# A fused adaLN block with 16-head attention: passes three pairs apart instead of four, maxima sent pair by pair, side tasks in other places, a tail in halves

## The chip, the cores and the metric

One NeuronCore of a Trainium2 chip. The metric is the device time of one execution in microseconds (us), the median of the runs. The engines are TensorE (PE, matrix products and transposes, its weight loads are shown apart as PEld), VectorE (DVE), ScalarE (ACT), GpSimd (POOL) and SyncE (SP), whose queue issues all DMAs of this kernel. Each engine runs its own list in order and waits on semaphores.

## The reference

```python
x = L0_attn_x                                     # (4, 512, 128) float32
mod = (_silu(L0_c) @ L0_wmod).reshape(4, 6, 1, -1)
sa, ca, ga, sb, cb, gb = (mod[:, i] for i in range(6))
ga = (2 * (ga >= 0) - 1) * jnp.maximum(jnp.abs(ga), 0.25)     # gb alike
h = _layernorm(x) * (1 + ca) + sa
# 16 heads of 8; ALiBi bias -|i-j| * 2**(-8h/16), causal mask, softmax
x = x + ga * attention(h, Wq, Wk, Wv, Wo)
h = _layernorm(x) * (1 + cb) + sb
# scores = h @ gate_w.T over 8 experts; chosen = argmax; expert e's 128x128 matrix
x = x + gb * (h + expert[chosen](h))
```

## The kernel before, in words

There are B = 4 batches of T = 512 positions, D = 128 features, 16 heads. Two heads make a pair; the 32 pairs (8 a batch) are the steps of the main loop, g, and each has three places, k = 0, 1, 2. Everything that an engine does is hung on a place (g, k); the tables at the head of the function say which. g % 8 is written below as the place's first number: "(5, 1)" is the second place of the sixth pair of each batch.

**Two passes.** Pass A of pair g computes scores with queries on the partitions (L646, bank a_bank, three banks) and DVE takes the maximum of each row, with the causal mask added (L1006, two heads a place; tiles of 512, of 384 and 128, and of 256 keys). Pass B of pair g - LAG, LAG = 4, computes the scores again with keys on the partitions (L656, b_bank, two banks), where the negative maxima are two more rows of q_stack, so ACT only has to take the exponential (L837, into probs). POOL zeroes the diagonal blocks (L492). PE multiplies the probs of four heads (a quad, two pairs) with the values (L695, into v_bank, in three value steps, at every second place), and ACT copies them to headsT.

**Maxima.** Behind each second pair DVE splits the maxima of four heads into two bf16 parts, neg_max (L1018, L1019). In the next pair but one place later, the task maxima transposes them (L530), ACT copies them to maxT (L818), and SP issues four DMAs of 2 KB into q_stack (L432). Pass B of an even pair waits for them in ready_b.

**Stacks.** q_stack and k_stack, two of each, hold for a whole batch the bf16 parts of queries and keys by rows. For the batches 1 to 3: query and key (L566, L568) in (2, 2) and (3, 2), ACT's proj and parts, POOL's split, then SP's store_parts into DRAM (L369, at (3, 2) for q and (4, 2) for k, three DMAs of 384, 256 and 128 KB) and fetch_parts (L385, at (4, 0) for q and (5, 0) for k, two DMAs of 384 KB, which wait until the store has landed). Pass A of the next batch's first pair waits in ready_a for all four. Batch 0's first two pairs are placed by matmuls instead (L727).

**Side tasks.** Everything else that needs a bank of its own goes through the one bank side, in the order of the places (SIDE, and SIDE_LAST behind pair 31): norm1, query, key, value, heads_back (heads turned back; DVE divides by the sums, L962, L964), attn, outproj (L589), norm2, gate (L594), expert_back, maxima. A norm is begin_stats and begin_root on DVE (L901 to L923), newton_steps on POOL, and end_norm on DVE (L948, normed).

**Experts.** For the batches 0 to 2, DVE (L1074) or POOL (L507) masks h2T by the chosen expert, from a broadcast of the one-hot rows through DRAM (chosen, 1 MB, L422), and PE adds up eight products (feeds, L541). The last batch computes all eight experts (L778) and DVE picks (L1121), then adds (L1125, final).

**Idle matmuls.** keep_clock (L604) multiplies zeros: 10 at the start, 4 and 3 around the first norm, 1 or 2 in each place of pairs 1 to 3, 2 in the tail.

**SP's order at a place**: store_parts, fetch_parts, one-hot store, chosen, then the DMAs of the tasks. At the start it issues x of batch 0, c, ident, wmod, the weights, place, the constant rows, causal, identb, x of batch 1, then batch 0's store and fetch, the remaining weights (ew_in 512 KB), the constant rows of the second stacks, and x of batches 2 and 3 (512 KB, L400).

Of the kernel before, what the change touches and what calls it, by code (L numbers as in the profile page):

```python
# [31 lines left out]
def adaln_block(nc, x, wqT, wkT, wvT, woT, gwT, ewT, cT, wmod, qrows, krows, place, ident, identb, causal,  # L32
# [45 lines left out]
    SIDE = {(0, 0): [("norm2", 2)], (0, 2): [("gate", 2)], (1, 2): [("norm1", -1)], (2, 0): [("expert_back", 3)],  # L78
            (2, 2): [("query", -1)], (3, 2): [("key", -1)], (5, 0): [("value", -1)], (5, 2): [("attn", 1)],
            (6, 0): [("outproj", 1)]}  # L80

    SIDE_LAST = {(8 * B, 0): [("norm2", B - 2)], (8 * B, 2): [("gate", B - 2)], (8 * B + 2, 0): [("expert_back", B - 3)],
                 (8 * B + 2, 2): [("ew_rows", 0)], (8 * B + 5, 2): [("attn", B - 1)],
                 (8 * B + 6, 1): [("outproj", B - 1)], (8 * B + 8, 0): [("norm2", B - 1)],
                 (8 * B + 8, 1): [("gate", B - 1)]}
# [88 lines left out]
    NORMS = [("norm1", 0)]  # L174
    for g in range(LAST):
        for k in range(3):
            if batch_at(N1_ROOT, g, k, 1) is not None:
                NORMS.append(("norm1", g // 8 + 1))
            if batch_at(N2_ROOT, g, k, -1, B - 1) is not None:
                NORMS.append(("norm2", g // 8 - 1))  # L180
    NORMS.append(("norm2", B - 1))

# [1018 lines left out]
```

## Time and profile before

| | us |
|---|---|
| runs before | 241.48 and 241.96, median 241.72 |
| the profiled execution, time | 240.74 |
| the profiled execution, span | 239.0 |
| PE, DVE, ACT, POOL busy | 194.6, 187.0, 135.8, 87.9 |
| mean granted TensorE clock, share of full | 0.986 |

The span is from the first to the last instruction on the engines; 1.7 us of the profiled execution's time lie around it.

### The profile page before, as it was taken

The page shows a single profiled execution, that of the slowest core. Times are in us where ns is not written, and L with a number is a line of the kernel's source. Part 1 is how long each engine was busy: PE and PEld are TensorE (multiplying, and loading weights), DVE is VectorE, ACT ScalarE, POOL GpSimd, SP SyncE. Part 2 cuts the span into 40 slices and gives each one's busy share as a digit, 9 for nine tenths or more (in the row PEclk, how much of TensorE's full clock was granted, in tenths as well). Part 3 has the DMA queues.
Part 4 walks back from the last instruction along what each step waited for, and adds up shares of the span by engine and source line. Part 5 has one row for each costly group of instructions (what it writes and reads, how often), then busy time and mean ns, then how long its engine had stood idle before and what let it go on. Part 6 is the DMA issues. An engine that isn't in the chain of part 4 may idle for free.

```text
span 239.0 us, 6207 instructions
## 1 busy us (share of the span) xinstructions
PE 194.6 (81%) x2093; PEld 107.5 (45%) x2093; DVE 187.0 (78%) x794; ACT 135.8 (57%) x271; POOL 87.9 (37%) x174
## 2 busy tenths in 40 slices
PE   7976697748767878749689999888899988989793
PEld 2732332424344355426344554465445535545393
DVE  3648989947997877999979969989998971375675
ACT  8126045737658786838686656786765768741200
POOL 0000308622442892255139924622523472220000
PEclk9999999989999999999999999999999998899999
DMA  5939992867000285800403963006000000600011
GB/s 150 179 92 323 241 156 112 139 162 122 4 1 6 96 157 153 132 0 4 177 5 134 204 145 53 1 5 221 4 4 0 4 1 4 222 4 0 0 47 44
DMA packets 16656, 20.98 MB, mean 88 GB/s; under 512 B 1881, under 2 KB 13553, under 8 KB 16113
## 3 DMA queue, kind: packets, MB, share of 16 engines
q1 hardware_dynamic: 16624, 20.59, 36.1%
q8 instruction: 17, 0.28, 0.5%
q14 instruction: 15, 0.11, 0.2%
HBM read 13.08 MB, written 7.36 MB: 86 GB/s over the span
## 4 chain that ended last, share of the span: by engine, by line
PE 50%; DVE 20%; issue 11%; ACT 10%; DMA 5%; SPq 2%; POOL 1%; DVEq 0%
PE v_bank L695 10%; DVE scored L1006 9%; PE e_bank L541 7%; PE b_bank L656 6%; PE side L530 6%; ACT probs L837 6%; PE a_bank L646 3%; DVE normed L948 3%; DMA q_stack<-maxT 2%; PE side L566 2%; PE side L589 2%; PE side L594 2%; DMA wmod_sb<-wmod 2%; DVE maxima L1006 2%; PE side L571 1%
## 5 line engine op out<-in xcount | busy, mean ns | idle before, releaser
L1006 DVE CUSTOM_DVE_ANT_0 scored<-a_bank,causal_sb 128x512 bf16<-128x512 f32 (+3 forms) x256 | 111.6, 487 | 18.8 <-PE a_bank L646 17.9
L837 ACT ACTIVATE probs<-b_bank 128x512 f32<-128x512 f32 x178 | 85.0, 523 | 32.4 <-PE b_bank L656 30.8
L656 PE MATMUL b_bank<-q_stack,k_stack 63*128 63x128 bf16 (+2 forms) x414 | 54.1, 243 | 21.7 <-ACT probs L837 10.2
L492 POOL TENSOR_SCALAR_AFFINE_SELECT probs<-probs 128x512 f32<-128x512 f32 x64 | 40.4, 657 | 63.2 <-ACT probs L837 63.2
L646 PE MATMUL a_bank<-k_stack,q_stack 54*128 54x512 bf16 (+3 forms) x256 | 58.0, 305 | 4.4 <-DVE maxima L1006 3.5
L656 PEld LDWEIGHTS b_bank<-q_stack,k_stack 63*128 63x128 bf16 (+1 forms) x414 | 24.6, 94 | 56.8 <-ACT probs L837 35.8
L695 PE MATMUL v_bank<-probs,v_aug 128*32 128x128 f32 (+2 forms) x896 | 45.8, 330 | 0.0
L695 PEld LDWEIGHTS v_bank<-probs,v_aug 128*32 128x32 f32 x896 | 23.3, 111 | 17.9 <-issue 11.7
L541 PE MATMUL e_bank<-masked,ew_sb 128*128 128x512 f32 x48 | 25.0, 617 | 0.0
L646 PEld LDWEIGHTS a_bank<-k_stack,q_stack 54*128 54x128 bf16 x256 | 18.4, 94 | 11.2 <-DVE maxima L1006 6.7
L1006 DVE DVE_READ_ACCUMULATOR2_ANT maxima<- 128x1 f32 x256 | 21.2, 83 | 0.0
L462 POOL TENSOR_TENSOR newton<-rstd 128x4 f32<-128x4 f32 x18 | 3.6, 198 | 32.0 <-DVE rstd L923 31.0
L1074 DVE TENSOR_TENSOR masked<-h2T,chosen 128x512 f32<-128x512 f32 x18 | 14.3, 825 | 0.0
L530 PE MATMUL side<-ident_sb,headsT 128*128 128x128 f32 x64 | 10.7, 291 | 3.2 <-ACT headsT L869 2.8
L474 POOL TENSOR_TENSOR parts<-proj,parts 128x512 bf16<-128x512 f32 x6 | 6.9, 1155 | 16.9 <-ACT parts L806 16.9
L818 ACT ACTIVATE maxT<-side 8x512 bf16<-8x512 bf16 x16 | 9.3, 582 | 5.9 <-PE side L530 5.5
L869 ACT ACTIVATE headsT<-v_bank 128x512 f32<-128x512 f32 x16 | 9.6, 602 | 3.6 <-PE v_bank L695 3.5
L530 PEld LDWEIGHTS side<-ident_sb,headsT 128*128 128x128 f32 x64 | 7.0, 145 | 7.1 <-issue 6.2
L530 PE MATMUL side<-ident_sb,normed 128*128 128x128 f32 x32 | 5.5, 300 | 5.7 <-DVE normed L948 5.7
L792 ACT ACTIVATE hT<-side,mod_sb 128x512 f32<-128x512 f32 x4 | 3.1, 777 | 11.2 <-PE side L530 11.2
L604 PE MATMUL v_bank<-idle_sb 128*128 128x512 bf16 x19 | 8.4, 603 | 1.2 <-POOL idle_sb L478 1.2
L541 PEld LDWEIGHTS e_bank<-masked,ew_sb 128*128 128x128 f32 x48 | 7.5, 189 | 3.6 <-issue 2.7
(130 smaller groups left out, 245.4 us busy)
## 6 DMA issues: line engine op xcount, KB each, us to landing
parts_scratch<-parts SPq DMA_DIRECT2D x8, 384.0 KB, 2.5
chosen<-onehot_scratch SPq DMA_DIRECT2D x3, 1024.0 KB, 4.8
q_stack<-parts_scratch SPq DMA_DIRECT2D x6, 384.0 KB, 6.0
k_stack<-parts_scratch SPq DMA_DIRECT2D x6, 384.0 KB, 6.0
parts_scratch<-parts SPq DMA_DIRECT2D x8, 256.0 KB, 2.8
parts_scratch<-parts SPq DMA_DIRECT2D x8, 128.0 KB, 2.6
q_stack<-maxT SPq DMA_DIRECT2D x64, 2.0 KB
out<-result SPq DMA_DIRECT2D x3, 256.0 KB, 3.5
```

What stands on the lines that cost most here:

```text
L492: nc.gpsimd.affine_select(out=diag, in_=diag, compare_op=ALU.is_ge, fill=0.0, base=0, pattern=[[0, TT], [1, 128]], channel_multiplier=-1)\
L530: last = nc.tensor.transpose(dst[:, 128 * t:128 * t + 128], src(t), idn)
L541: nc.tensor.matmul(e_bank[:, :], ew_sb[:, e, :], masked[:, e, :], start=(e == 0), stop=(e == E - 1)).then_inc(experts_fed, 1)
L604: nc.tensor.matmul(bank[:, :], idle_sb[:, 0:128], idle_sb[:, :], start=True, stop=True)
L646: return nc.tensor.matmul(a_bank[(6 * g + 2 * k + h) % AB][:, at:at + keys], q_stack[b % 2][lo:lo + R_MAX, q0:q0 + 128], k_stack[b % 2][lo ...
L656: return nc.tensor.matmul(bank_of_b(6 * g + 2 * k + h)[:, at:at + cols], k_stack[b % 2][lo:hi, k0:k0 + 128], q_stack[b % 2][lo:hi, q0:q0 + ...
L695: last = nc.tensor.matmul(v_bank[32 * c:32 * c + 32, 128 * qt:128 * qt + cols], v_aug[:, b % 2, kt, 4 * quad + c, :], probs[:, u % 2, c, a ...
L818: ins = nc.scalar.activation(maxT[:, n % 2, :], side[0:8, 0:256].bitcast(bf16), ACT.Copy)
L837: nc.scalar.activation(probs[:, u % 2, 2 * (g % 2) + par, P_AT[k]:P_AT[k] + WIDTH[k]], bank_of_b(n)[:, 0:WIDTH[k]], ACT.Exp).then_inc(b_em ...
L869: nc.scalar.activation(headsT[:, :], v_bank[:, :], ACT.Copy).then_inc(v_emptied, 1)
L1006: last = nc.vector.tensor_tensor_reduce(out=scored[:, n % 4, at:at + keys], in0=a_bank[n % AB][:, at:at + keys], in1=causal_sb[:, T - keys:T],
L1074: nc.vector.tensor_tensor(masked[:, e, :], h2T[:, b % 2, :], chosen[:, e, :], ALU.mult)\
```

## The change

1. LAG is 3. Maxima are split, transposed, copied (four rows of maxT) and sent (two DMAs of 2 KB) for each pair: pair g's in (g + 1, 1) where g is even and in (g + 1, 2) where it is odd. Pass B of every pair waits for its own.
2. Side tasks other than heads_back and maxima stand in odd pairs: expert_back (1, 0), norm1 (1, 2), query (3, 0), key (3, 2), attn (5, 0), outproj (5, 2), value (7, 0), norm2 (7, 2). ACT evacuates norm1 in (2, 0) and key in (4, 0). The gate product goes to e_bank, in (0, 1), with its choice on DVE there.
3. STORE is at (4, 0) and (5, 2), FETCH at (5, 1) and (6, 2), and fetch_parts comes behind the place's tasks on SP. Feeds and masks have new places; one mask more of a batch is POOL's.
4. The norms between the first and the last are ended by ACT (normalise, two tiles in each of two places) with scale and shift; POOL computes the shift (minus_mean, two more instructions). Batch 1's statistics and root stand ahead of the query's split of batch 0, its x is loaded ahead of place, and wmod ahead of ident.
5. Idle matmuls: none ahead of the first norm's transposes (4 before), one behind (3), in the places of pairs 1 and 2 only, none in the tail.
6. Behind the last pair the tail is written out: heads, attn, output product, normed, h2T and gate go in halves of two tiles on banks of their own, batch 2's eight feeds stand in their waits, and the last expert is picked in two halves.

The diff, cut to its core:

```diff
-    FILL_START, FILL_NORM, FILL_AFTER, FILL_PLACE, FILL_TASK = 10, 4, {"norm1": 3, "key": 2}, 2, 1
-    FILL_BACK = 2
-    LAG = 4
+    FILL_START, FILL_NORM, FILL_AFTER, FILL_PLACE, FILL_TASK = 10, 0, {"norm1": 1, "key": 2}, 2, 1
+    LAG = 3
...
+    SIDE = {(1, 0): [("expert_back", 3)], (1, 2): [("norm1", -1)], (3, 0): [("query", -1)], (3, 2): [("key", -1)],
+            (5, 0): [("attn", 1)], (5, 2): [("outproj", 1)], (7, 0): [("value", -1)], (7, 2): [("norm2", 1)]}
+    SIDE_LAST = {(8 * B + 1, 0): [("expert_back", B - 3)], (8 * B + 1, 2): [("ew_rows", 0)]}
+    GATE, ONEHOT, CHOSEN = (0, 1), (1, 0), (1, 2)
+    LATER = {"norm1": (2, 0), "key": (4, 0)}
+    FEED = {(4, 1): [0], (5, 0): [1], (5, 2): [2], (6, 1): [3, 4], (6, 2): [5], (7, 0): [6], (7, 1): [7]}
+    MASK_DVE = {(3, 0): [0], (3, 2): [2], (4, 0): [3], (4, 2): [4]}
+    MASK_POOL = {(3, 0): [1], (5, 0): [5, 6], (6, 0): [7]}
+    FEED_LAST = {}
+    FEED_HEADS, FEED_DIVIDE, FEED_ATTN, FEED_NORM = 0, 1, 2, range(3, 8)
+    MASK_LAST_DVE, MASK_LAST_POOL = {(2, 2): [0, 2], (3, 1): [4, 6, 7]}, {(2, 2): [1, 3], (3, 0): [5]}
...
-    N1_STATS, N1_ROOT, N1_END = (7, 0), (0, 0), (1, 0)
-    N2_STATS, N2_ROOT, N2_END = (6, 1), (6, 2), (7, 2)
-    STORE, FETCH = {(3, 2): 0, (4, 2): 1}, {(4, 0): 0, (5, 0): 1}
-    LAST = 8 * B + 9
+    N1_STATS, N1_ROOT, N1_END = (7, 0), (0, 0), [(1, 0), (1, 1)]
+    N2_STATS, N2_ROOT, N2_END = (6, 0), (6, 1), [(7, 0), (7, 1)]
+    STORE, FETCH = {(4, 0): 0, (5, 2): 1}, {(5, 1): 0, (6, 2): 1}
+    LAST = 8 * B + LAG + 2
...
-        if g % 2 == 0 and k == 1 and 0 <= g // 2 - 1 < NP // 2:
-            found.append(("maxima", g // 2 - 1))
+        if (g % 2, k) in ((1, 1), (0, 2)) and 1 <= g <= NP:
+            found.append(("maxima", g - 1))
...
-                        for c in range(4):
-                            pair = (4 * n + c) // 2 % PAIRS
-                            at = R_HALF * (c % 2) + R_MAX
-                            dst = q_stack[n // QUADS % 2][at:at + 2, pair * T:(pair + 1) * T]
-                            sp.dma_start(dst, maxT[2 * c:2 * c + 2, n % 2, :]).then_inc(max_rows[n % 2], 16)
+                        b, pair = divmod(n, PAIRS)
+                        for par in range(2):
+                            at = R_HALF * par + R_MAX
+                            dst = q_stack[b % 2][at:at + 2, pair * T:(pair + 1) * T]
+                            sp.dma_start(dst, maxT[2 * par:2 * par + 2, n % 2, :]).then_inc(max_rows[n % 2], 16)
...
+                if 0 <= g // 8 + 1 < B and g >= 0 and (g % 8, k) in FETCH:
+                    fetch_parts(g // 8 + 1, FETCH[g % 8, k])
...
-                if k == 0 and g % 2 == 0:
-                    pe.wait_ge(max_rows[g // 2 % 2], 64 * (g // 4 + 1))
+                if k == 0 and h == 0:
+                    pe.wait_ge(max_rows[g % 2], 32 * (g // 2 + 1))
...
+            feed_expert(FEED_HEADS, B - 2)
+            dve, act = emptied(len(USES))
+            pe.wait_ge(side_by_dve, dve)
+            pe.wait_ge(side_by_act, act)
+            pe.wait_ge(b_emptied, 6 * NP)
+            for half in range(2):
+                pe.wait_ge(last_heads, half + 1)
+                half_turned(HEADS_BANKS, lambda t: headsT[:, 128 * t:128 * t + 128], half, last_heads_turned)
+            feed_expert(FEED_DIVIDE, B - 2)
+            for half in range(2):
+                pe.wait_ge(last_attn, half + 1)
+                half_turned(ATTN_BANKS, lambda t: attn[:, t, :], half, last_attn_turned)
...
+            def normalise(n, src, half):
+                act.wait_ge(rstd_ready, n)
+                act.wait_ge(side_filled, USE[NORMS[n - 1]] + 1)
+                for t in (2 * half, 2 * half + 1):
+                    last = nc.scalar.activation(normed[:, t, :], src[:, t, :], ACT.Identity, bias=shift[:, t:t + 1],
+                                                scale=rstd[:, t:t + 1])
+                if half:
+                    last.then_inc(norm_done, 1)
...
-                if g % 2 == 1 and k == 2:
+                if k == 2:
                     dve.wait_ge(a_emptied, 6 * (g + 1))
...
+            dve.wait_ge(loaded_x1, 16)
+            begin_stats(x_sb[:, 1, :, :])
+            begin_root(1)
```

## Rows read from the trace of the kernel before

**Rows 1.** Busy us, share of the span and instructions of each engine
```profile
PE 194.6 (81%) x2093; PEld 107.5 (45%) x2093; DVE 187.0 (78%) x794; ACT 135.8 (57%) x271; POOL 87.9 (37%) x174
```
**Rows 2.** Windows: from:to, us, PE, PEld, DVE, ACT, POOL busy, clock, DMA, GB/s
```profile
0.00:20.69 20.69, 16.83 (x55) 8.48 (x55) 10.95 (x48) 9.11 (x11) 0.83 (x6) 1.00 0.70 173
20.69:39.43 18.74, 15.10 (x81) 5.88 (x80) 17.26 (x83) 5.59 (x10) 5.79 (x15) 1.00 0.85 174
39.43:51.08 11.65, 6.08 (x72) 3.41 (x72) 7.81 (x37) 6.82 (x16) 6.20 (x8) 1.00 0.87 201
51.08:56.09 5.01, 4.06 (x45) 1.91 (x42) 3.55 (x17) 3.28 (x8) 1.64 (x3) 0.66 0.62 111
...
61.22:87.61 26.39, 19.31 (x266) 10.24 (x266) 22.33 (x100) 19.02 (x41) 15.99 (x31) 1.00 0.16 47
87.61:106.62 19.01, 13.82 (x198) 8.65 (x194) 16.72 (x76) 12.39 (x25) 8.45 (x23) 1.00 0.57 108
106.62:134.65 28.03, 24.03 (x288) 12.72 (x288) 25.70 (x109) 19.21 (x41) 15.92 (x26) 1.00 0.29 88
134.65:153.57 18.92, 17.76 (x207) 9.89 (x204) 16.06 (x73) 12.61 (x26) 9.82 (x23) 1.00 0.48 98
153.57:195.10 41.53, 38.51 (x478) 21.06 (x478) 38.21 (x169) 28.11 (x59) 16.53 (x31) 1.00 0.10 34
195.10:211.77 16.67, 13.94 (x186) 8.20 (x190) 5.23 (x16) 13.27 (x29) 5.05 (x8) 0.90 0.25 83
211.77:239.02 27.25, 20.96 (x166) 14.72 (x158) 18.21 (x51) 2.66 (x4) 0.00 (x0) 1.00 0.07 20
```
**Rows 3.** Waits between 46 and 52 us: in total, times, longest
```profile
PEld b_bank L656 <- DMA q_stack<-maxT: 3.2, 1, 3.2
```
**Rows 4.** Timeline of SP's queue: start, us, what it issues, how many
```profile
28.33 0.42 SPq L400 DMA_DIRECT2D x_sb<-x  x1
...
42.69 0.84 SPq L385 DMA_DIRECT2D q_stack<-parts_scratch  x2
43.58 2.42 SPq L432 DMA_DIRECT2D q_stack<-maxT  x4
46.05 1.47 SPq L369 DMA_DIRECT2D parts_scratch<-parts  x3
52.15 0.83 SPq L385 DMA_DIRECT2D k_stack<-parts_scratch  x2
...
64.10 2.38 SPq L432 DMA_DIRECT2D q_stack<-maxT  x4
...
130.76 0.85 SPq L385 DMA_DIRECT2D q_stack<-parts_scratch  x2
...
139.71 0.84 SPq L385 DMA_DIRECT2D k_stack<-parts_scratch  x2
```
**Rows 5.** Landing of the q fetch at 42.7, the k fetch at 52.1, L400
```profile
DMA to landing us min/median/max: 5.0/6.1/7.2
...
DMA to landing us min/median/max: 4.9/5.9/6.9
...
DMA to landing us min/median/max: 8.4/8.4/8.4
```
**Rows 6.** Timeline at the start, DVE's norm and PE's idle matmuls
```profile
7.67 1.11 DVE L948 TENSOR_SCALAR normed<-x_sb,meanvar,rstd 128x128 f32<-128x128 f32 x4
...
8.63 1.87 PE L604 MATMUL v_bank<-idle_sb 128*128 128x512 bf16 x4
```
**Rows 7.** Groups of instructions: count, busy, mean ns, idle before
```profile
L818 ACT ACTIVATE maxT<-side 8x512 bf16<-8x512 bf16 x16 | 9.3, 582 | 5.9 <-PE side L530 5.5
...
L948 DVE TENSOR_SCALAR normed<-x_sb,meanvar,rstd 128x128 f32<-128x128 f32 x16 | 5.4, 400 | 0.0
...
L1018 DVE TENSOR_SCALAR neg_max<-maxima 128x16 bf16<-128x16 f32 x16 | 3.8, 235 | 0.6
```
**Rows 8.** Timeline of DVE behind the last exponential
```profile
211.40 4.90 DVE L1074 TENSOR_TENSOR masked<-h2T,chosen 128x512 f32<-128x512 f32 x8
```

More of the change, by code:

```diff
@@ L75, in adaln_block @@
     P_AT = [0, 512, 1024]
[L78 to L85, printed above, removed]
@@ L171, in by_act @@
         return emptied(USE[name, n] + 1)[1]
[L174 to L181, printed above, removed]
+    NORMS = [("norm1", 0), ("norm1", 1)] + [root_at(g, k) for g in range(LAST) for k in range(3) if root_at(g, k)] \
+        + [("norm2", B - 1)]
     ctx = ExitStack()
@@ L531, in turned, with gate @@
                 return last
+            def gate(bank, n):
+                for t in range(TT):
+                    last = nc.tensor.matmul(bank[:, E * t:E * t + E], h2T[:, n % 2, 128 * t:128 * t + 128],
+                                            gw_sb[:, :], start=True, stop=True)
+                return last
             def feed_expert(e, b):
@@ L590, in task @@
                                                 wo_gated[:, n, :], start=True, stop=True)
-                if name == "gate":
-                    pe.wait_ge(side_by_act, by_act("norm2", n))
-                    for t in range(TT):
-                        last = nc.tensor.matmul(side[:, E * t:E * t + E], h2T[:, n % 2, 128 * t:128 * t + 128],
-                                                gw_sb[:, :], start=True, stop=True)
                 if name == "expert_back":
@@ new lines, in _ @@
+            for half in range(2):
+                pe.wait_ge(last_normed, half + 1)
+                half_turned(ATTN_BANKS, lambda t: normed[:, t, :], half, last_normed_turned)
+            pe.wait_ge(e_emptied, B - 1)
+            turned(v_bank, lambda t: backT[:, 128 * t:128 * t + 128], ident_sb[:, :]).then_inc(back_filled, 1)
+            for half in range(2):
+                pe.wait_ge(last_h2T, half + 1)
+                for t in (2 * half, 2 * half + 1):
+                    last = nc.tensor.matmul(side[:, E * t:E * t + E], h2T[:, (B - 1) % 2, 128 * t:128 * t + 128],
+                                            gw_sb[:, :], start=True, stop=True)
@@ L779, in _ @@
+            last.then_inc(last_gate, 1)
+            for n, (e, first, end, bank) in enumerate(PIECES):
+                if bank is v_bank:
+                    pe.wait_ge(back_added, 1)
+                if bank is side:
+                    pe.wait_ge(onehot_ready, B)
+                if n == E:
+                    pe.wait_ge(selected, 1)
+                for t in range(first, end):
+                    last = nc.tensor.matmul(bank[:, 128 * t:128 * t + 128],
                                             h2T[:, (B - 1) % 2, 128 * t:128 * t + 128], ew_gated[:, e, :],
@@ L851, in _ @@
                 .then_inc(mod_copied, 1)
+            before = []
             for g, k in PLACES:
@@ L875, in _ @@
                         .then_inc(e_emptied, 1)
+                before = feeds(g, k)
                 if batch_at(ONEHOT, g, k, -2, B - 1) is not None:
```

283 lines of the change are left out of this document (165 added, 118 removed).

## The prediction

> **What bounds the kernel now.** I read the busy shares first [rows 1]: TensorE (PE) is busy 81% and VectorE (DVE) 78%, so no engine is the bound all the time. Then I cut the span where pair 0, 4, 6, 7, 8, 13, 16, 21 and 24 begin on DVE, where the second pass of pair 28 begins on ScalarE (ACT), and where its last exponential ends [rows 2]. What to see there: pairs 0 to 3 have the first pass alone (18.74 us, 4.7 a pair, DVE busy 92%); from pair 4 to 31 both passes run, and 155.7 us go to 28 pairs, 5.6 each; the last four pairs have only the second pass left (16.67 us); then 27.25 us of tail. In pairs 21 to 31 PE is busy 93 to 94% of the time, in pairs 16 to 20 DVE 92%, elsewhere neither: there hand-overs count.
>
> One stretch stands out. In 39.43 to 51.08 PE works 6.08 of 11.65 us. The waits [rows 3] give a wait of 3.2 us of PE for the transfer of maxT into q_stack, and the stretch after it has the granted clock at 0.66 on the mean: the clock fell to the 1.2 GHz level after those idle 3 us, and that pair took 5.01 us. SP's queue [rows 4] shows why the wait: the four maxT copies of 2 KB were issued at 43.58 to 46.0, right behind two q_stack fetches of 384 KB (42.69, the second landing 7.2 us after its issue, at 50.2) [rows 5]. PE went on at about 50.5. A small copy lands when the bulk that was issued ahead of it has landed.
>
> The same rows give the chain by which the next batch's stacks are loaded. From the issue of the q fetch at 42.69 to the issue of the k fetch at 52.15 are 9.5 us, although the store of k's parts was issued from 46.05 on (it landed behind the q fetch, and the k fetch waits for it); the k fetch's second half lands 0.4 + 6.9 us later [rows 5], at 59.4. In all 16.7 us. For the third batch, 130.76 to 139.71 to about 147: 16.3 us. Pair 8 began at 61.22 and its PE work shortly before, so even now the first of these chains ends only 1.4 us ahead of its use.
>
> **The change part by part.**
>
> *Start.* Of the idle matmuls around the first norm, seven of 512 columns become one; each takes 0.43 us (4 in 1.87 with the last one's drain, the fourth begun at 9.9 [rows 6]), which is the 1.2 GHz level. The four ahead of the transposes end at 10.3 but the transposes could go when normed is done (at 8.8 [rows 6]), so 1.5 us; of the other three, two stand before the query product (12.42) which then starts right after hT: 0.2. I take 1.7 us. The statistics and the root of batch 1, some 1.8 us of DVE, move in front of the query's remainder, where DVE stands idle from the gates (about 10.8) to ACT's first parts: free. Pair 0 then starts at 20.7 - 1.7 = 19.0. Bounds: 0.5 us (a key product at 1.2 GHz: 0.9 more) to 2.0.
>
> *Pairs 0 to 2.* At the old rate of 4.7 us [rows 2] pair 3 would begin 14.1 us after pair 0, less 0.6 us, the net of the normed that leaves DVE in pair 1 and of two more splits: at 32.5. But the distance is now three pairs, so pair 3 also begins pair 0's second pass, and that needs pair 0's maxima in q_stack. Their copies can be issued at about 27.5, behind the load of x for batches 2 and 3 (issued at 28.33 with 8.4 us to landing [rows 4, 5]: lands at 36.7, now 35.0). By the rule read off above PE starts at 35.3 and DVE at 35.9. Before, four pairs' distance hid this. Over 3 us idle again, so the slow clock again, as in pair 6 [rows 2]. Pair 3 has the query and key products in it: 5.3 us; pair 4, 4.5. Pair 5 begins at 45.7.
>
> *Pairs 5 to 7, the heart of it.* The q fetch moves from (4, 0) to (5, 1), and there behind the wait for pair 4's maxima; the k store moves from (4, 2) to (5, 2), so it is queued behind the q fetch as before, and the k fetch to (6, 2). The maxima of pair 4 are on SP some 3 us after their pair begins (in pair 8, begun at 61.22, the first copy was issued at 64.10 [rows 4]), two copies of 0.6 us follow, and the fetch goes at +4.2. With 16.7 us of chain PE can begin pair 8 at +20.9 minus 0.4, DVE at +20.9: 66.6. Pairs 5 to 7 need only about 13 us of work (17.8 before [rows 2], less the 3.3 of waiting and 1 of slow clock). So 7.5 us with all engines idle, against 61.22 before: 5.4 later. Bounds: 2 us later (no wait at pair 3), 6.5 later (startup gain lost).
>
> *The same at pairs 13 and 21.* (5, 1) of a later batch comes 4.9 us after the pair begins (attention's transposes ahead of it), at pair 21 5.7 (a feed too). 4.9 + 17.0 and 5.7 + 16.3 are 21.8 and 22.0 us for three pairs; rows 2 have 19.01 and 18.92: +2.8 and +3.1. What the other edits save in these pairs is covered by this wait.
>
> *The other pairs.* Per batch four more maxima tasks. A split is two DVE instructions of 0.2 us, each with a wait after it: about 0.4. PE's four transposes take 0.32 of issue, maxT on ACT 0.58 [rows 7]. So 1.5 us more on DVE, 1.3 on PE, 2.3 on ACT. The norms' subtract and scale leave DVE (4 x 0.40, twice a batch: 3.2 us [rows 7]) for ACT, half a norm in each of two places, behind its exponentials: by ACT's 128-column work, no row of before shows it, between 0.2 and 0.6 each; I take 0.3, so 2.4 a batch. One mask of a batch goes from DVE to GpSimd (POOL): 0.8 less. Where DVE is the bound, in pairs 8 to 12 and 16 to 20, I take 1.5 and 0.2 us off (in the second stretch choose now sits in pair 16 with heads and the root); where PE is, in pairs 24 to 31, 1.6 on: the transposes, and three feeds of 1.05 us that now stand in one pair. Together nothing. Bounds: -5 and +6.
>
> *Behind pair 31.* The second pass ends three pairs later, not four. The four took 16.67 us, with a stretch of slow clock and norm2 and gate in them. Three at ACT's 2.8 us of exponentials, one headsT, and a hand-over, 3.5 each: 10.5. So 6.2 less. Bounds: 4 to 7.
>
> *Tail, 27.25 us.* By halves two engines work at once: heads, attn, output product, h2T. Before, DVE reached the last inv_sum at 216.2, 4.4 us after the last exponential, after eight masks in one piece of 4.90 us [rows 8]. Now there are five on DVE (3.1 us), but the broadcast for them is issued only in pair 33, lands 1.6 us after the last exponential, and DVE comes to the heads at +4.8. The halves give back those 0.4 up to normed, then 1.3 us up to the gate, and a last expert in two halves lets final and its copy start 0.6 sooner: 1.9 us less. Bounds: 0.5 to 4.
>
> *A rule of the skill.* The row shows the 2 KB copy landing at about 50.5, behind 768 KB that landed at 50.2 [rows 4, 5]. The Trainium skill, DMA: Bandwidth & Descriptors, section Queues, rings and completion order, says that a copy of few partitions runs on only as many of the 16 rings, that each ring is consumed in order, and that completion over all is not first in, first out. By that, a small copy could overtake bulk that is late on other rings; the trace shows none of it here.
>
> **Sum**, on the profiled execution (span 239.0, time 240.7): +5.4 to pair 8, -1.5, +2.8, -0.2, +3.1, +1.6, -6.2, -1.9 = +3.1. Span 242.1, time 243.8. The runs shown have a median of 241.7, 1.0 above the profiled one, so this is 0.9 to 1.3% slower; I forecast 244.0. A measurement of this kernel can tell about 2% from no change: under 236.9 or over 246.6.
>
> **Rivals.**
> *The transfers don't bind* (the other side: faster). Small copies overtake bulk and the k store overtakes the q fetch. Then the wait at pair 3 (3.4 us, and 0.8 of slow clock) goes, and each chain is only the two fetches in a row, 7.5 + 7.3 = 14.8 us, 1.9 less three times: 243.8 - 9.9 = 234. It decides as soon as the k fetch is issued before the q fetch has landed. Against it: the k stores before, issued from 46.05, landed only just before 52.15, behind the q fetch [rows 4]. For it: the copies of maxT have no landing of their own in the trace.
> *Only the first wait is absent*: the queue has drained when pair 0's maxima come. 243.8 - 4.2 = 239.6. Against it: the 8.4 us of x.
> *The transfers bind and ACT becomes late too.* It does 4.7 us more a batch, in order ahead of exponentials for which PE has two banks. If ten of the sixteen new maxT copies, those outside the waits, show in full, 5.8 us: 249.6. For it: with two banks, PE stands for every exponential that comes late. Against: ACT is busy only 65 to 72% from pair 8 to pair 31 [rows 2].
> *The clock.* If without the idle matmuls the 2.4 GHz level comes later, 1 to 2 us of start are lost: 245.5. It is inside the forecast's range.
>
> **How the numbers follow.** Forecast 0.52 (own range 240 to 248, with the clock rival), transfers don't bind 0.16, only the first absent 0.12, ACT late too 0.20. Under 236.9: nearly all of the first rival, 0.15. Over 246.6: the ACT rival and 0.08 of the forecast, 0.28. Within: 0.57. The unknown ends (dense pairs -5 to +6, pair 8, tail) add up by root of squares to some 6 us; the range is 235 to 250.
>
> **What would show it.** Pair 0's first max near 19.0. A wait of PE for maxT of about 3 us at 32 to 35. Pair 8 starting near 66, with some 7 us in which all engines are idle and the last thing to land is the k fetch; shorter such gaps before pairs 16 and 24. In the last stretches, second pass over 10 to 11 us after pair 31's start plus one pair, and a tail of 25 us. If pair 8 begins before 62, or the k fetch is issued less than 9 us after the q fetch, the heart of this is wrong; if the dense pairs average above 5.8 us without waits for transfers, the ACT rival is right.

## The result, and the profile after

The changed kernel takes 261.09 us (median), the kernel before beside it 240.52: 1.0906 times as long, 95% interval 1.0848 to 1.0963. The forecast was 244.0 with a range of 235 to 250: the side was right, the size was not, by 11 us over the end of the range. Some executions of each kernel are over 1.5% longer than its fastest one; the medians include them and the ratios do not. The profiled execution took 261.09, with a span of 259.4 and a mean granted clock of 0.908; before it was 239.0 and 0.986.

The page of the changed kernel: the span, the busy shares that answer to [rows 1], and the granted clock in 40 slices of 6.5 us.

```profile
span 259.4 us, 6429 instructions
...
PE 200.6 (77%) x2144; PEld 114.7 (44%) x2144; DVE 186.1 (72%) x801; ACT 151.0 (58%) x314; POOL 97.4 (38%) x191
...
PEclk9689959798589999975699999979999999997999
```

The engines do little more work than before, PE 6.0 us more and DVE 0.9 less, in 20.4 us more of time. So the loss is idle time and slow clock, and the last line shows the second: seven groups of slices at 5 to 7 tenths. The first lies in the start, five lie at waits of PE (pairs 3, 8, 16 and 24, tail), and one, at 45.7 to 49.1 us, in pair 4, behind no long wait.

The windows of the changed kernel, cut where pairs 0, 3, 5, 7, 8, 13, 16, 21 and 24 begin on DVE, where the second pass of pair 29 begins, and behind its last exponential (columns as in [rows 2]).

```profile
0.00:19.12 19.12, 14.57 (x49) 6.66 (x49) 12.52 (x59) 9.04 (x11) 4.88 (x20) 0.82 0.67 186
19.12:36.09 16.97, 10.89 (x68) 4.96 (x67) 11.26 (x55) 6.04 (x12) 0.00 (x0) 0.88 0.97 192
36.09:48.87 12.78, 10.06 (x76) 4.28 (x73) 8.79 (x37) 8.40 (x19) 8.83 (x10) 0.77 0.16 62
48.87:57.39 8.52, 7.20 (x116) 4.05 (x113) 8.03 (x38) 6.95 (x15) 3.77 (x7) 0.98 0.39 76
57.39:69.95 12.56, 3.92 (x53) 2.89 (x50) 4.60 (x22) 3.82 (x10) 1.65 (x3) 0.71 0.70 141
69.95:97.00 27.05, 22.39 (x306) 12.46 (x303) 22.17 (x103) 21.64 (x47) 15.59 (x32) 0.94 0.09 32
97.00:119.41 22.41, 13.90 (x181) 9.06 (x178) 15.11 (x72) 13.71 (x31) 8.59 (x24) 0.88 0.54 108
119.41:151.72 32.31, 27.68 (x325) 15.99 (x323) 26.74 (x112) 23.16 (x51) 17.65 (x31) 0.87 0.16 59
151.72:172.99 21.27, 18.21 (x188) 9.86 (x186) 14.56 (x69) 13.19 (x29) 10.30 (x24) 0.98 0.56 114
172.99:217.79 44.80, 40.51 (x522) 22.94 (x519) 38.07 (x174) 31.84 (x68) 17.70 (x34) 0.97 0.10 32
217.79:229.34 11.55, 9.39 (x139) 5.79 (x132) 3.96 (x11) 9.97 (x23) 3.68 (x6) 1.00 0.30 104
229.34:259.36 30.02, 21.86 (x164) 15.74 (x156) 20.30 (x52) 3.19 (x8) 4.78 (x3) 0.94 0.08 23
```

Read beside [rows 2], each stretch against the one that answers to it, this gives the whole of the longer span, 20.3 us:

| stretch | before | after | difference | forecast | missed by |
|---|---|---|---|---|---|
| up to pair 8 | 61.22 | 69.95 | +8.7 | +5.4 | +3.3 |
| pairs 8 to 12 | 26.39 | 27.05 | +0.7 | -1.5 | +2.2 |
| pairs 13 to 15 | 19.01 | 22.41 | +3.4 | +2.8 | +0.6 |
| pairs 16 to 20 | 28.03 | 32.31 | +4.3 | -0.2 | +4.5 |
| pairs 21 to 23 | 18.92 | 21.27 | +2.4 | +3.1 | -0.7 |
| pairs 24 to 31 | 41.53 | 44.80 | +3.3 | +1.6 | +1.7 |
| second pass alone | 16.67 | 11.55 | -5.1 | -6.2 | +1.1 |
| tail | 27.25 | 30.02 | +2.8 | -1.9 | +4.7 |

Waits of PE over the whole changed kernel: in total, times, longest.

```profile
PE b_bank L665 <- DMA k_stack<-parts_scratch: 8.5, 1, 8.5
...
PE b_bank L665 <- DMA q_stack<-maxT: 3.9, 1, 3.9
PE a_bank L780 <- DVE attn L1190: 3.2, 1, 3.2
```

The first is pair 8, the second pair 3, the third the tail; the two before pairs 16 and 24 (3.0 and 2.3 us) stand in the trace without a releaser. SP's queue around the first of them, to be read beside [rows 4]:

```profile
53.20 0.95 SPq L398 DMA_DIRECT2D q_stack<-parts_scratch  x2
54.19 1.74 SPq L382 DMA_DIRECT2D parts_scratch<-parts  x3
57.57 1.20 SPq L442 DMA_DIRECT2D q_stack<-maxT  x2
61.77 0.84 SPq L398 DMA_DIRECT2D k_stack<-parts_scratch  x2
```

The landings that answer to [rows 5], counted from each issue: of the q fetch at 53.2, of k's store at 54.2, of the k fetch at 61.8, and of the x load at 27.2.

```profile
DMA to landing us min/median/max: 4.6/5.5/6.5
...
DMA to landing us min/median/max: 6.5/6.5/6.6
...
DMA to landing us min/median/max: 4.9/5.9/6.9
...
DMA to landing us min/median/max: 9.4/9.4/9.4
```

53.64 + 6.5 is 60.1 for the q fetch; k's store, issued at 55.19 at the latest, lands at 61.7, and the k fetch is issued at 61.77 and landed at 62.1 + 6.9 = 69.0. Pair 8 begins on DVE at 69.95. This is the chain of the prediction, 21.1 us from pair 5 to pair 8 for the 20.9 forecast.

What was not in it is the clock. Windows of the changed kernel: the end of the wait before pair 8 and what follows it, the wait before pair 16 and that pair, a stretch of the tail's wait and what follows.

```profile
62.80:69.90 7.10, 0.70 (x9) 0.73 (x10) 0.00 (x0) 0.01 (x1) 0.00 (x0) 0.50 0.68 110
69.95:73.00 3.05, 3.05 (x38) 1.81 (x36) 2.78 (x14) 2.29 (x5) 1.81 (x5) 0.50 0.00 0
...
114.00:119.41 5.41, 1.84 (x14) 1.50 (x14) 0.49 (x4) 1.80 (x6) 0.00 (x0) 0.50 0.60 78
119.41:128.03 8.62, 8.62 (x82) 5.66 (x79) 6.09 (x32) 3.81 (x9) 4.00 (x16) 0.52 0.00 0
...
234.00:236.90 2.90, 0.00 (x0) 0.00 (x0) 2.87 (x6) 0.00 (x0) 1.36 (x1) 0.99 0.00 0
236.90:240.30 3.40, 3.36 (x10) 2.24 (x11) 0.32 (x2) 0.77 (x2) 0.00 (x0) 0.50 0.00 0
```

A granted clock of 0.50 is the 1.2 GHz level. After a stretch of mostly idle time (the clock was down from 62.8 and from 114.0 us on) PE works on at 0.50 while busy all the time, for 3.1 us in pair 8, for nearly all of pair 16's 8.62 us, for 3.4 us in the tail. The Trainium skill, TensorE: Matmul & The Clock Gate, section What's actually happening, says that the throttled level is the default and activity releases it. The rows agree as to idleness before; that the return takes nearly all of pair 16, with PE 8.62 of 8.62 us busy, is more than I had drawn from it.

### The profile page after: what moved, and what is told of

It is laid out like the page before. It is cut to its first block, busy times and chain, and to the rows that moved or that the text cites. A ratio compares the mean times of both kernels' runs of the same rounds, so it can differ in the third digit from the quotient of the medians.

```text
span 259.4 us, 6429 instructions
## 1 busy us (share of the span) xinstructions
PE 200.6 (77%) x2144; PEld 114.7 (44%) x2144; DVE 186.1 (72%) x801; ACT 151.0 (58%) x314; POOL 97.4 (38%) x191
## 3 DMA queue, kind: packets, MB, share of 16 engines
q1 hardware_dynamic: 16624, 20.59, 32.2%
## 4 chain that ended last, share of the span: by engine, by line
PE 37%; DVE 16%; ACT 14%; DMA 13%; issue 12%; POOL 4%; SPq 4%; DVEq 0%; ACTq 0%; POOLq 0%
PE v_bank L704 8%; ACT probs L896 7%; PE b_bank L665 6%; PE side L540 5%; PE e_bank L557 4%; DVE scored L1093 4%; DMA parts_scratch<-parts 4%; DMA q_stack<-maxT 3%; DMA k_stack<-parts_scratch 3%; PE side L580 2%; DVE masked L1159 2%; PE a_bank L655 2%; ACT normed L883 2%; DMA chosen<-onehot_scratch 2%; ACT maxT L866 1%
## 5 line engine op out<-in xcount | busy, mean ns | idle before, releaser
L665 PE MATMUL b_bank<-q_stack,k_stack 63*128 63x128 bf16 (+1 forms) x424 | 57.7, 255 | 29.5 <-DMA k_stack<-parts_scratch 8.5
L655 PE MATMUL a_bank<-k_stack,q_stack 54*128 54x512 bf16 (+3 forms) x256 | 60.1, 320 | 1.9 <-DVE maxima L1093 0.9
L665 PEld LDWEIGHTS b_bank<-q_stack,k_stack 63*128 63x128 bf16 (+1 forms) x424 | 26.9, 99 | 64.6 <-issue 30.3
L704 PE MATMUL v_bank<-probs,v_aug 128*32 128x128 f32 (+2 forms) x896 | 47.9, 344 | 0.4 <-POOL probs L502 0.4
L704 PEld LDWEIGHTS v_bank<-probs,v_aug 128*32 128x32 f32 x896 | 24.6, 115 | 18.3 <-issue 12.8
L866 ACT ACTIVATE maxT<-side 4x512 bf16<-4x512 bf16 x32 | 18.7, 584 | 19.7 <-PE side L540 19.5
L655 PEld LDWEIGHTS a_bank<-k_stack,q_stack 54*128 54x128 bf16 x256 | 19.1, 97 | 7.2 <-DVE maxima L1093 2.6
L540 PE MATMUL side<-ident_sb,headsT 128*128 128x128 f32 x60 | 10.2, 295 | 6.2 <-ACT headsT L930 2.7
L517 POOL TENSOR_TENSOR masked<-h2T,chosen 128x512 f32<-128x512 f32 x11 | 14.0, 1282 | 2.6 <-DMA chosen<-onehot_scratch 2.6
L540 PE MATMUL side<-identb_sb,neg_max 128*4 128x128 bf16 x128 | 12.8, 225 | 0.4 <-ACT parts L854 0.4
L1159 DVE TENSOR_TENSOR masked<-h2T,chosen 128x512 f32<-128x512 f32 x13 | 11.5, 906 | 1.5 <-DMA chosen<-onehot_scratch 1.5
L540 PEld LDWEIGHTS side<-identb_sb,neg_max 128*4 128x4 bf16 x128 | 8.8, 87 | 2.3 <-ACT parts L854 0.7
```

The lines of the kernel that those rows point to most:

```text
L517: nc.gpsimd.tensor_tensor(masked[:, e, :], h2T[:, b % 2, :], chosen[:, e, :], ALU.mult)\
L540: last = nc.tensor.transpose(dst[:, 128 * t:128 * t + 128], src(t), idn)
L655: return nc.tensor.matmul(a_bank[(6 * g + 2 * k + h) % AB][:, at:at + keys], q_stack[b % 2][lo:lo + R_MAX, q0:q0 + 128], k_stack[b % 2][lo ...
L665: return nc.tensor.matmul(bank_of_b(6 * g + 2 * k + h)[:, at:at + cols], k_stack[b % 2][lo:hi, k0:k0 + 128], q_stack[b % 2][lo:hi, q0:q0 + ...
L704: last = nc.tensor.matmul(v_bank[32 * c:32 * c + 32, 128 * qt:128 * qt + cols], v_aug[:, b % 2, kt, 4 * quad + c, :], probs[:, u % 2, c, a ...
L866: ins = nc.scalar.activation(maxT[:, n % 2, :], side[0:4, 0:256].bitcast(bf16), ACT.Copy)
```

## The experiments

Two theories stood after the result. Theory 1: the chain of fetches, x ahead of the maxima, the slow clock behind each wait and the tail's masks are the loss, each by itself. Theory 2: the dense pairs and the placement cost it, and the waits only take up slack. Ratios are to the kernel before, run beside each group of experiments (its medians there were 241.41 for e1 to e4, 239.05 for e5 to e7, 242.19 for e8 to e10).

| kernel | median us | ratio, 95% interval | span, clock |
|---|---|---|---|
| e1 fetches early | 249.39 | 1.0343 (1.0256 to 1.0431) | 247.3, 0.945 |
| e2 clock kept | 256.45 | 1.0661 (1.0593 to 1.0729) | 256.6, 0.960 |
| e3 bulk later | 256.19 | 1.0626 (1.0566 to 1.0686) | 254.7, 0.924 |
| e4 masks on DVE | 260.38 | 1.0806 (1.0727 to 1.0885) | 258.4, 0.927 |
| e5 e1 + e3 + e4 | 244.11 | 1.0172 (1.0096 to 1.0248) | 243.1, 0.943 |
| e6 before, maxima by pair | 267.45 | 1.1198 (1.1125 to 1.1271) | 264.3, 0.922 |
| e7 e6 with LAG 3 | 275.57 | 1.1453 (1.1375 to 1.1531) | 271.5, 0.899 |
| e8 e7, the change's places for maxima | 266.22 | 1.1011 (1.0794 to 1.1228) | 263.3, 0.883 |
| e9 e5, fetches halved | 236.21 | 0.9860 (0.9770 to 0.9951) | 234.6, 0.971 |
| e10 e9, tail's masks moved | 238.67 | 0.9953 (0.9889 to 1.0016) | 237.9, 0.950 |

**e1: store and fetches in earlier places of the changed kernel.**

```diff
-    STORE, FETCH = {(4, 0): 0, (5, 2): 1}, {(5, 1): 0, (6, 2): 1}
+    STORE, FETCH = {(4, 0): 0, (5, 0): 1}, {(4, 2): 0, (5, 2): 1}
```

> The changed kernel with one thing put back in part: k is stored at (5, 0) instead of (5, 2), q is fetched at (4, 2) and k at (5, 2), instead of (5, 1) and (6, 2). Theory 1, the chain of transfers sets when pairs 8, 16 and 24 begin: the chain starts some 5 us earlier, PE's idle time before pair 8 falls from 8.4 us to about 3, those before pairs 16 and 24 (3.0 and 2.3 us) go, and with them the long stretch at 1.2 GHz around pair 16: 261.1 - 5.3 - 5.3 - 3 = about 247.5. Theory 2, the dense pairs themselves became longer (more tasks on ACT, on the one bank side, on PE): the waits are taken up by work that comes late anyway, and less than 4 us go: 257 or more.

11.7 us less than the changed kernel. Pairs 5 to 7, 13 to 15 and 21 to 23 took 18.9, 19.1 and 18.7 us, for 21.1, 22.4 and 21.3. Those are 8.1 us, and pair 16 behind a shorter wait took 6.46 for 8.62: clock. Another 1.3 us came ahead of pair 5, where nothing was edited. The places of the fetches are the largest single piece of the loss.

**e2: idle matmuls in the waits of the changed kernel** (8 of 512 columns before pair 3, 30, 10 and 8 before the pairs below, 12 in the tail's wait).

```diff
+    FILL_WAIT = {(8, 0): 30, (16, 0): 10, (24, 0): 8}
...
+                if (g, k) == (LAG, 0):
+                    keep_clock(8, b_bank[0])
+                if (g, k) in FILL_WAIT:
...
+                    keep_clock(FILL_WAIT[g, k], e_bank)
...
             feed_expert(FEED_DIVIDE, B - 2)
+            keep_clock(12, v_bank)
```

> The changed kernel with idle matmuls in PE's waits: 8 before pair 3's scores, 30 before pair 8's, 10 before pair 16's, 8 before pair 24's, 12 before the last attention's transposes. Theory 1, the clock that falls in these waits costs as much again as the waits: pair 8 and the pairs 16 and 17 run as before the change (5.4 and 5.5 us instead of 8.6 and 5.7), the tail is 1.5 us shorter: about 6 us less, 255. Theory 2, only the waits count: no more than 1 us less, or 1 us more where idle matmuls stand in the way.

4.6 us less, with no wait of the data shortened. Windows of it, before the start of pair 16 (118.48) and of that pair:

```profile
110.00:119.00 9.00, 7.11 (x48) 3.48 (x52) 1.87 (x9) 4.26 (x11) 0.45 (x1) 0.62 0.54 88
...
118.48:125.08 6.60, 5.67 (x89) 3.79 (x86) 6.25 (x32) 4.67 (x10) 4.49 (x17) 1.00 0.02 4
```

The clock is at 1.00 in all of pair 16. Pairs 16, 17 and 24 took 6.60, 4.85 and 5.40 us for 8.62, 5.71 and 6.46: 3.9 us. Pair 15 took 11.94 for 10.85, since the ten idle matmuls ended at 117.9, 1 us behind the landing of pair 16's data, so 2.8 us are left of it. The tail became 2.2 us longer, 32.2 for 30.0. Most of that is no effect of idle matmuls: the broadcast of chosen took 7.5 us from issue to landing (4.6 in the changed kernel), so DVE's masks began 4.1 us behind the last exponential and not 1.2.

```profile
chosen<-onehot_scratch SPq DMA_DIRECT2D x1, 1024.0 KB, 7.5
...
228.60 5.97 DVE L1167 TENSOR_TENSOR masked<-h2T,chosen 128x512 f32<-128x512 f32 x5 [4.43 <-DMA chosen<-onehot_scratch]
```

Why the broadcast was late is not known. The idle matmuls of the tail ended 0.9 us behind the attention that they were to wait for.

**e3: rows of the second stacks and x of batches 2 and 3 issued in (2, 2), behind pair 1's maxima.**

```diff
-            rows(1)
-            sp.dma_start(x_sb[:, 2:B, :, :], ...)
...
+                if (g, k) == (2, 2):
+                    rows(1)
+                    sp.dma_start(x_sb[:, 2:B, :, :], ...)
```

> The changed kernel with the constant rows of the second stacks and x of batches 2 and 3 (1 MB) issued behind pair 1's maxima at (2, 2), not at the start. Theory 1, small copies land behind the bulk issued ahead of them: the wait of 3.9 us before pair 3 goes, the slow clock of pairs 3 and 4 with it (2 us), and since all later chains hang on it, the end comes 5 to 6 us earlier: 255.5. Theory 2, the copies of pair 0's maxima are late for another reason (ACT or SP): the wait stays within 1 us of 3.9, and the time within 1 us of 261.

4.9 us less. Pair 3 began 3.74 us behind pair 2 instead of 7.66, pairs 3 and 4 took 10.01 us for 12.78. Only the bulk was moved, so it was the bulk issued 0.5 us and more ahead of pair 0's small copies that kept them. But in the changed kernel they did not wait for all of it:

```profile
27.18 0.42 SPq L412 DMA_DIRECT2D x_sb<-x  x1
...
35.33 0.28 PE L665 MATMUL b_bank<-q_stack,k_stack 63*128 63x128 bf16 x1 [3.93 <-DMA q_stack<-maxT]
```

x, issued at 27.18, had landed 9.4 us later, at 36.6, and PE worked on with the copies from 35.33 on. The Trainium skill, DMA: Bandwidth & Descriptors, section Queues, rings and completion order, says that completion over all rings is not first in, first out; that PE worked on 1.3 us ahead of the last of x agrees. So the rule that the prediction read off, a small copy lands when the bulk ahead of it has landed, is a little too strong: it waited for most of x. Not all of the 6.7 us at pair 5 reached the end: pair 24 took 8.74 us here, with a clock of 0.51 in it.

**e4: all eight masks of the last feeds on DVE.**

```diff
-    MASK_LAST_DVE, MASK_LAST_POOL = {(2, 2): [0, 2], (3, 1): [4, 6, 7]}, {(2, 2): [1, 3], (3, 0): [5]}
+    MASK_LAST_DVE, MASK_LAST_POOL = {(2, 2): range(4), (3, 1): range(4, 8)}, {}
```

> The changed kernel with all eight masks of batch 2 on DVE again, none on POOL. Theory 1, DVE's five masks took 5.98 us because POOL ran three at the same time: eight take 8 x 0.61 = 4.9 us, the last inv_sum comes 1.1 us earlier, 260. Theory 2, a mask takes 1.2 us behind the transfer whatever POOL does: eight take 9.6 us, and the time grows by 3 us, 264.

Timeline behind the last exponential, first the changed kernel, DVE's and POOL's rows (they answer to [rows 8]):

```profile
230.53 5.98 DVE L1159 TENSOR_TENSOR masked<-h2T,chosen 128x512 f32<-128x512 f32 x5 [1.47 <-DMA chosen<-onehot_scratch]
...
230.57 4.78 POOL L517 TENSOR_TENSOR masked<-h2T,chosen 128x512 f32<-128x512 f32 x3 [2.60 <-DMA chosen<-onehot_scratch]
```

Then this kernel, DVE alone:

```profile
232.13 4.90 DVE L1159 TENSOR_TENSOR masked<-h2T,chosen 128x512 f32<-128x512 f32 x8 [1.55 <-DMA chosen<-onehot_scratch]
```

Five masks beside POOL's three take 5.98 us, eight without POOL 4.90. The tail took 27.55 us for 30.02, with the clock at 1.00 in it. Of these 2.5 us only 1.0 is in the span and 0.7 in the median: pair 24 begins 1.5 us later than in the changed kernel, though nothing was edited ahead of it. Up to pair 8 the two agree (69.97 and 69.95; pair 3 took 7.63 for 6.51, but pair 4 5.00 for 6.27). Of the rest 1.0 us is pair 8. Its windows, first the changed kernel, then this one:

```profile
69.95:75.42 5.47, 5.47 (x74) 3.24 (x71) 5.10 (x27) 3.71 (x8) 3.52 (x14) 0.72 0.00 0
...
69.97:76.47 6.50, 6.50 (x74) 3.47 (x71) 5.11 (x27) 3.71 (x8) 4.39 (x17) 0.59 0.01 3
```

The same 74 matmuls, PE busy all the time, at a lower granted clock: it came back later. Pair 15 (11.47 for 10.85) makes most of the other 0.5 us. What decides when the clock returns was not found.

**e5: the edits of e1, e3 and e4 together.**

> The changed kernel with the edits of e1_fetch_early, e3_bulk_later and e4_masks_dve together. Theory 1, three separate causes (the chain of fetches, the bulk ahead of the first maxima, POOL beside DVE in the tail) with the slow clock behind them: their effects add up, -11.7, -4.9 and -2.5 (the tail of e4 was 2.5 us shorter), about 242, the time of the kernel before. Theory 2, they have one cause in common (less idle time, so the clock stays up in any of them): at most 15 us go, 246 or more.

17.0 us less than the changed kernel; the three by themselves gave 11.7, 4.9 and 0.7, 17.3 in sum. So they hardly overlap (the expectation counted e4 with the 2.5 us of its tail and came to 242), and theory 2 falls for 17 of the 20 us: 1.7% over the kernel before are left. What the dense pairs cost all the same, e9 shows.

**e6: the kernel before with maxima sent pair by pair,** in place (g + 1, 1) for every pair, LAG still 4.

```diff
-        if g % 2 == 0 and k == 1 and 0 <= g // 2 - 1 < NP // 2:
-            found.append(("maxima", g // 2 - 1))
+        if k == 1 and 1 <= g <= NP:
+            found.append(("maxima", g - 1))
...
-                if k == 0 and g % 2 == 0:
-                    pe.wait_ge(max_rows[g // 2 % 2], 64 * (g // 4 + 1))
+                if k == 0 and h == 0:
+                    pe.wait_ge(max_rows[g % 2], 32 * (g // 2 + 1))
```

> The kernel before with one part of the change: maxima split, transposed and sent for each pair, in the second place of the next one; the distance stays four. Theory 1, sixteen more splits of 0.4 us on DVE and copies of 0.6 us on ACT are partly hidden: +2 to +4 us against before, with shorter waits at pair 6 (two copies less in front). Theory 2, they are on the path in each dense pair: +6 us or more.

A miss: 28 us more than the kernel before beside it, not a few. Its wait:

```profile
PE side L530 <- DVE attn L964: 22.2, 13, 2.6
```

Thirteen times PE's transposes for the maxima stand behind the heads that it turned back into the same bank in the same place, until DVE has divided them. Two tasks of the one bank, side, in one place cost a whole round of hand-overs here; pair 21 took 10.99 us. So maxima by pairs can't be had in one place for all pairs; part 1 of the change puts those of odd pairs elsewhere, and e8 tries that.

**e7: e6 with LAG 3 and the bulk later, as in e3.**

> e6_pairwise with the distance at three and the 1 MB of later loads issued behind pair 1's maxima, all places of tasks, stores and fetches as before the change. The distance itself, theory 1: one pair with the first pass alone (4.7 us) and one with the second alone (4.2) become one with both (5.6): 3.3 us less than e6_pairwise. Theory 2, the shorter way from a pair's maxima to its second pass makes new waits in dense pairs: no gain, or a loss, against e6_pairwise.

Another miss: some 6 us more than e6 by the two ratios, instead of less. The expectation's second theory, new waits, is what came. At three pairs' distance the maxima that stand behind the heads are late for the second pass as well:

```profile
PE side L531 <- DVE attn L965: 18.6, 15, 2.4
PE b_bank L657 <- DMA q_stack<-maxT: 8.4, 3, 3.4
```

Two of the three waits for copies, 5.5 of the 8.4 us, lie later than 55 us, in pair 6 and after; in e6 no wait for these copies is over 0.9 us. My reading is that a shorter distance is worth its second pass (11.6 for 16.7 us in the changed kernel) only if maxima are sent in time.

**e8: e7 with the maxima in (g + 1, 1) for even and (g + 1, 2) for odd g,** as in the change.

```diff
-        if k == 1 and 1 <= g <= NP:
+        if (g % 2, k) in ((1, 1), (0, 2)) and 1 <= g <= NP:
```

> e7_distance3 with the maxima at the places of the change, (g + 1, 1) of an even pair and (g + 1, 2) of an odd one. Theory 1, e6 and e7 were slow because heads_back and maxima shared a place and the one bank side: PE stood behind DVE's division in every second pair (26 and 22 us of waits for attn). Now only gate and query share a place with maxima, in two pairs of eight: 12 us or more off e7's 275.6, 260 or less. Theory 2, the splits, transposes and copies for each pair cost that much wherever they stand: within 4 us of 275.

9.4 us less than e7 by the medians, 10 to 11 by the ratios: the waits for the heads' division fall from 18.6 in fifteen to 2.4 in one:

```profile
PE b_bank L657 <- DMA q_stack<-maxT: 6.9, 4, 2.9
...
PE side L531 <- DVE attn L965: 2.4, 1, 2.4
```

At 266.2, and a ratio of 1.1011, it is still some 20 us over e5, which differs by the side tasks in odd pairs, ACT's norms, the gate's bank and the tail, and by its fetches. These were not taken apart.

**e9: e5 with each fetch in two parts.** Rows of the next batch's pairs 0 to 3 are fetched first, at (4, 2) and (5, 2), those of pairs 4 to 7 in (6, 2), and the next batch's pair 4 waits for the second part.

```diff
-                        if b == 0 else ((0, PAIRS, stacked[b % 2]),):
+                        if b == 0 else ((half * PAIRS // 2, PAIRS // 2, (stacked, stacked_late)[half][b % 2]),):
...
+                if 0 <= g // 8 + 1 < B and g >= 0 and (g % 8, k) == (6, 2):
+                    fetch_parts(g // 8 + 1, 0, 1)
+                    fetch_parts(g // 8 + 1, 1, 1)
...
+                if pair == PAIRS // 2 and b >= 1 and k == 0 and h == 0:
+                    pe.wait_ge(stacked_late[b % 2], 16 * 4 * ((b + 1) // 2))
```

> e5_three with the fetches of q and k for pairs 0 to 3 of the next batch alone at (4, 2) and (5, 2), those for pairs 4 to 7 at (6, 2), with a wait of their own at pair 4. Theory 1, what is left of the waits at pairs 6, 7 and 15 in e5_three is the chain of 768 KB transfers: the chain to the next batch's first pair shrinks by half of each fetch, 7 us, and the waits go: 5 to 7 us off 244.1, 238. Theory 2, the chain before the fetch (split on POOL, store) is what lasts: at most 2 us.

7.9 us less than e5, and 1.4% less than the kernel before. That interval lies below 1, but the difference is less than the 2% from which I call a kernel faster, so against the kernel before it is a likely small gain and no more. SP's queue in it:

```profile
51.31 0.81 SPq L399 DMA_DIRECT2D k_stack<-parts_scratch  x2
...
53.41 0.90 SPq L399 DMA_DIRECT2D q_stack<-parts_scratch  x2
```

and its window of pairs 5 to 7:

```profile
43.25:56.41 13.16, 10.92 (x170) 6.67 (x171) 12.57 (x61) 10.81 (x24) 5.32 (x10) 1.00 0.56 157
```

Three pairs in 13.16 us at a clock of 1.00, the "about 13 us of work" of the prediction, without the 7.9 us of chain. This also shows what the dense pairs cost at nearly full clock: pairs 8 to 12 took 26.63 us here, 16 to 20 30.00, 24 to 31 44.10, against 26.39, 28.03 and 41.53 before: 4.8 us more, where I had 0.1 less. The granted clock was 1.00 in the first and the third; in pair 16 it began at half, but that pair took 6.50 us here and 6.60 in e2 at 1.00, so this cost is not clock.

**e10: e9 with two of the tail's masks ahead of the last heads and six behind.**

> e9_fetch_halves with two masks ahead of the last heads on DVE and six behind them, where DVE waited for the attention's transposes and the output product. Theory 1, the last heads wait only for DVE's masks: 6 x 0.61 = 3.7 us move behind them, of which 1.9 us lie in DVE's idle time: 1.9 us off e9. Theory 2, the heads wait for the broadcast (the first mask starts with it): less than 0.5 us.

Inconclusive. The first inv_sum of the last heads came 3.3 us after the last exponential, as wanted, but the tail took 28.09 us for 28.58, 0.5 less where I expected 1.9. The median is 2.5 us over e9's, and pair 18, which was not touched, took 7.34 us for 5.19 with slow clock at 115 to 122 us.

## Why the prediction was right and wrong

*Right.* Pair 0 at 19.0 (19.12). Pair 3 at 35.9 behind x (36.09; PE idle 3.9 us for maxT; e3 takes it away, though x itself landed only at 36.6). The chain of fetches from pair 5, 20.9 (21.1; e1 and e9 shorten it, and the time follows). Pairs 13 to 15 and 21 to 23, 21.8 (4.9 + 17.0 is 21.9) and 22.0 (22.4 and 21.3). The second pass alone, 10.5 (11.55; three pairs of 5.04, 3.25 and 3.26, the first with the gate and the last maxima in it beside the headsT that I had counted). Both rivals in which the transfers don't bind are refuted by the landings and by e3 and e9.

*Right with some luck.* The 21.1 for 20.9 hides two errors that cancel. From the issue of the q fetch to the last landing were 15.8 us (53.20 to 69.0) where I took 16.7, and DVE began pair 8 another 1.0 us later, for which the sum had nothing. By my own sign, "the k fetch is issued less than 9 us after the q fetch", the heart would be wrong: it was issued 8.6 us after. The sign was set too tight; k's store still landed at 61.7, behind the q fetch at 60.1, and the k fetch waited for it.

*The rival on ACT is not settled.* At nearly full clock (e9) the dense pairs took 5.6 us on the mean, under the 5.8 that I had named, and 5.8 in the changed kernel with its slow clock. But pairs 16 to 20 took 6.0 in e9, and the 4.8 us that the dense pairs cost are near that rival's 5.8. Its mechanism does not show in PE's waits for exponentials: 8.8 us in 19 there, 10.2 in 19 before. ACT's normed took 0.48 us each for the 0.3 that I had taken.

*Wrong, the price of slow clock behind a wait.* The steps "5.3 us; pair 4, 4.5" at pair 3 and "1 of slow clock" for a wait, and no slow clock at all behind the waits before pairs 8, 16 and 24. Pairs 3 and 4 took 12.78 us for 9.8, and without the wait (e3) 10.01, so 2.8 of those 3.0 us are the wait's after-effect. Pair 16 took 8.62 at 0.52 and 6.5 when less slow (e1, e3, e9). Against e9 the changed kernel lost 0.4, 2.3 and 0.7 us in the dense stretches, 3.4 in sum, much of it clock; e2 got 3.9 us back in pairs 16, 17 and 24, 2.8 when its longer pair 15 is counted. With pairs 3 and 4 that is some 6 us of the 17.3 that the sum missed. I had read one wait and one slow pair in the trace before [rows 2, 3] and took its 1 us as the price of each; there are five waits with slow clock in the changed kernel, and the pair behind one of them stayed slow for nearly all of its 8.6 us. In the clock rival I asked only about the start.

*Wrong, the dense pairs.* "Together nothing" was 4.8 us by e9: +0.2 in pairs 8 to 12 where I had -1.5, +2.0 for -0.2, +2.6 for +1.6. It is within the bounds of -5 to +6 that I gave, but I took the middle. I had subtracted DVE's saving in pairs 8 to 12 and 16 to 20, and it was not there. Windows of e9 over them:

```profile
56.41:83.04 26.63, 21.11 (x304) 11.68 (x302) 22.01 (x105) 21.56 (x47) 15.54 (x32) 1.00 0.17 46
101.72:131.72 30.00, 25.29 (x325) 14.49 (x323) 26.80 (x112) 23.34 (x52) 17.60 (x31) 0.95 0.18 64
150.41:194.51 44.10, 39.28 (x521) 22.43 (x518) 38.15 (x175) 32.11 (x69) 17.65 (x34) 1.00 0.10 33
```

Against [rows 2] DVE's busy time changed by -0.3, +1.1 and -0.1 us. It fell in pairs 13 to 15 (16.72 to 15.11 in the changed kernel) and 21 to 23 (16.06 to 14.56), where the transfers bind anyway. PE's rose by 1.8, 1.3 and 0.8, ACT's by 2.5, 4.1 and 4.0. Which of these, or which hand-over, makes the 4.8 us was not tried.

*Wrong, the tail.* "1.9 us less" was 2.8 more. First, "five on DVE (3.1 us)": beside POOL's three they took 5.98 ([rows 8] had eight alone in 4.90). inv_sum came 7.1 us after the last exponential, not 4.8, and PE, idle for 3.2 us, went on at 0.50. In e4 it came 6.1 us after, PE was idle for 2.2 us and the clock stayed at 1.00: 2.5 us back. Second, the later broadcast: even with eight masks on DVE inv_sum comes 6.0 to 6.3 us after the last exponential (e4, e5, e9), against 4.4 before, since the masks can't begin until 1.2 to 1.5 us after it; before, they began 0.4 us ahead of it. Third, the halves: from that inv_sum to the end e4 took 21.5 us at a clock of 1.00, the kernel before 22.8, so 1.3 us of gain are seen where the sum had 2.3. In e5 and e9, with PE at 0.50 in the tail for 3.4 us, it was 22.5. A tail in one piece behind the same loop was not run, so what the halves are worth by themselves stays open.

*Taken together* the 17.3 us missed are about 6 of clock, 4.9 of dense pairs (4.8 more for 0.1 less), 4.7 of tail (some of it clock too), and the rest 1 us in the second pass and under 1 at each chain. The part that is clock is worked out from differences between kernels, not measured by itself.

What stays open: why pair 18 takes 5.19 us in most runs and 7.34 in e5 and e10. Windows of e5:

```profile
117.00:120.00 3.00, 1.75 (x22) 1.14 (x26) 1.52 (x10) 2.35 (x7) 0.00 (x0) 1.00 0.03 7
120.00:127.00 7.00, 6.55 (x67) 3.59 (x68) 4.26 (x20) 4.07 (x9) 1.23 (x2) 0.51 0.43 151
```

PE was busy 1.75 of 3 us, with no long wait, and then ran at 0.51 for 7 us. In e9 PE has the same work there and the same 1.75 of 3 us:

```profile
111.00:114.00 3.00, 1.75 (x26) 1.20 (x28) 1.45 (x7) 2.34 (x7) 0.00 (x0) 1.00 0.03 7
114.00:119.00 5.00, 4.08 (x70) 2.32 (x62) 4.17 (x21) 4.17 (x9) 1.22 (x2) 1.00 0.60 211
```

and kept 1.00. My reading, which no run tests by itself, is that an edit elsewhere shifts such stretches in time and so moves a run by some 2 us either way; effects of that size (e4's loss, e10's) can't be put down to the edit.

## What to carry to other kernels

Price a new wait of PE at its own length and again the pair or two behind it at half clock (here 1 to 3 us a wait), unless work without dependencies can stand in it. Before moving a fetch later, write the chain from issue to last landing beside the time that the loop has left at full speed, and ask which part of the data the first consumers need: here halving the fetches gave 7.9 us on top of what better places had given. A smaller grain of hand-over (maxima by pairs) pays only if its tasks don't meet others of the same bank in one place.
